# Eight result banks in one ring, the eighth pass without the leading stream's next half, and new turns

**Trace summary.** How to read it: one execution, slowest core, us unless ns; L and a number is a source line. 1 busy time by engine, 2 the same in 40 slices (tenths; PEclk the granted TensorE clock), 3 DMA queues, 4 the chain that set the end, 5 groups by cost and what they waited for, 6 DMA issues and landing times. The chain is left out here.

```text
span 4993.3 us, 97444 instructions
## 1 busy us (share of the span) xinstructions
PE 4078.1 (82%) x38655; PEld 2833.0 (57%) x38655; DVE 3236.5 (65%) x8464; ACT 2059.6 (41%) x4978; POOL 671.0 (13%) x1030
## 2 busy tenths in 40 slices
PE   2688888888888898888888888888888888888883
PEld 1455565656556566656556565555656565555652
DVE  3467767576766757676775767677675767677661
ACT  1245353534435353444435353443535344353530
POOL 1010201102010111101020110102011010102002
PEclk9689889798888889888888988898898988798897
DMA  4000000000000000000000000000000000000013
GB/s 125 1 2 1 7 1 7 1 3 5 1 7 1 6 2 7 2 1 7 1 7 1 6 2 6 2 1 7 1 7 1 4 4 1 7 1 6 2 33 89
DMA packets 70922, 46.81 MB, mean 9 GB/s; under 512 B 13095, under 2 KB 67488, under 8 KB 70226
## 3 DMA queue, kind: packets, MB, share of 16 engines
q1 hardware_dynamic: 65024, 33.82, 2.4%
q0 software_dynamic: 2048, 3.85, 0.3%
q10 hardware_dynamic: 3378, 2.64, 0.2%
HBM read 30.14 MB, written 10.50 MB: 8 GB/s over the span
## 5 line engine op out<-in xcount | busy, mean ns | idle before, releaser
L728 PE MATMUL banks<-scratch 32*128 32x512 f32 x2112 | 584.3, 764 | 74.8 <-ACT scratch L1635 36.2
L838 ACT ACTIVATE scratch<-banks 128x512 f32<-128x512 f32 x528 | 276.5, 600 | 254.6 <-PE banks L762 254.4
L301 ACT ACT_TABLE_LOAD x293 | 375.9, 1283 | 10.1 <-PE banks L1055 4.9
L874 DVE TENSOR_REDUCE scratch<-banks 128x4 f32<-128x512 f32 x528 | 330.0, 683 | 59.5 <-PE banks L728 36.1
L728 PEld LDWEIGHTS banks<-scratch 32*128 32x128 f32 x2112 | 205.3, 214 | 255.6 <-issue 84.8
L1650 ACT ACTIVATE scratch<-scratch,ssm_A 128x256 f32<-128x256 f32 x512 | 229.5, 500 | 264.5 <-DVE scratch L1707 251.9
L1562 PE MATMUL banks<-scratch,w_ident 128*128 128x256 f32 x1024 | 282.6, 399 | 57.0 <-DVE scratch L1713 56.9
L1707 DVE TENSOR_TENSOR_SCAN scratch<-scratch 128x512 f32<-128x512 f32 x256 | 313.2, 1224 | 12.6 <-ACT scratch L1650 5.2
L1846 PE MATMUL banks<-scratch 32*32 32x32 f32 (+1 forms) x11152 | 251.8, 206 | 48.8 <-issue 28.1
L1846 PEld LDWEIGHTS banks<-scratch 32*32 32x32 f32 (+1 forms) x11152 | 219.6, 119 | 101.9 <-issue 73.0
L1192 PE MATMUL banks<-experts,scratch 128*128 128x128 f32 x1792 | 261.3, 294 | 9.1 <-ACT scratch L1228 6.3
(11 more groups left out here) (515 smaller groups left out, 8932.7 us busy)
## 6 DMA issues: line engine op xcount, KB each, us to landing
experts<-in_e_W SPq DMA_DIRECT2D x16, 256.0 KB, 5.4
w_e_W<-in_e_W SPq DMA_DIRECT2D x3, 704.0 KB
expert_in<-scratch SPq DMA_DIRECT2D x1, 2048.0 KB, 14.2
scratch<-expert_in SPq DMA_DIRECT2D x8, 256.0 KB, 4.6
expert_out<-scratch SPq DMA_DIRECT2D x8, 256.0 KB, 2.3
scratch<-residual SPq DMA_DIRECT2D x8, 256.0 KB
out<-scratch SPq DMA_DIRECT2D x8, 256.0 KB
experts<-in_e_w SPq DMA_DIRECT2D x1, 1792.0 KB, 7.8
```

What stands on the lines that cost most here:

```text
L301: act.preload_act_table_set(name)
L728: last = pe.matmul(row_tiles(t), lhs[r, col(s)], rhs[r, s], start=True, stop=letter == "S" and mask is None, skip_group_check=True)
L838: P.give(act.activation(pT[:, s % 2, j, :], t, ACT.Exp), f"{nm}.T{s}{j}")
L874: P.give(dve.tensor_reduce(negm[:, s, NI * j:NI * j + NI], row_tiles(t), X, ALU.max, negate=True), f"{nm}.S{s}{j}")
```

**Starting point.**

| | before |
|---|---|
| median of 3 runs | 4992.15 us (4987.52 to 4992.7) |
| the profiled execution, its own time | 4994.97 us |
| span of its profile | 4993.3 us |
| TensorE matmul (PE) busy | 4078.1 us, 82% |
| VectorE (DVE) busy | 3236.5 us, 65% |
| ScalarE (ACT) busy | 2059.6 us, 41% |
| granted TensorE clock, mean | 0.86 of full speed |
| warming matmuls (line 2354) | 1128, 175.6 us |

**Computes.**

```
x = x + _L0_attn_ref(_layernorm(x, axis=-1), ...)                       # L0_delta
x = x + _L0_xattn_ref(_layernorm(x, axis=-1), ctx_1024, ctx_1024, ...)  # L0_cross
x = x + _L0_ffn_ref(_layernorm(x, axis=-1), ...)                        # L0_ffn
x = x + _L1_attn_ref(_layernorm(x, axis=-1), ...)                       # L1_attn
x = x + _L1_xattn_ref(_layernorm(x, axis=-1), ctx_1024, ...)            # L1_mix
x = x + _L1_ffn_ref(_layernorm(x, axis=-1), ...)                        # L1_moe, 8 experts, all computed
x = x + _L2_attn_ref(_layernorm(x, axis=-1), ...)                       # L2_attn
x = x + _L2_xattn_ref(_layernorm(x, axis=-1), ctx_1024, ctx_1024, mask_BxSxS2_if1, ...)  # L2_cross
x = x + _L2_ffn_ref(_layernorm(x, axis=-1), ...)                        # L2_moe, 14 experts, all computed
x = x + _L3_attn_ref(_layernorm(x, axis=-1), ...)                       # L3_mamba, a selective scan
x = x + _L3_xattn_ref(_layernorm(x, axis=-1), ctx_1024, mask_BxS2_bk0, ...)  # L3_cross
x = x + _L3_ffn_ref(_layernorm(x, axis=-1), ...)                        # L3_moe, 8 experts, 512 places each
return x
```

**Change tried.** All eight banks are now one ring. A sum that takes long to complete (the output of L1_moe and the scan's sum in L3_mamba) is opened with `hold=True`: its bank is passed over by the ring until it is closed. All other results, the outputs to the residual among them, take the next bank. The loop now has seven rounds, and a separate stretch "last" is the eighth pass: in it stream 1 does only L2_attn to L3_moe, and nothing is loaded for a next group; the padding sequences are gone from the inputs. The turns of the rounds are new (872 letters for TensorE where there were 945; 68 of them "w" where there were 141), and the last stretch has its own (720 for TensorE, 100 of them "w").

```diff
--- before.py
+++ after.py
@@ -45,7 +45,7 @@
 CAP = B * L // E3
 LOT3 = 4
 LOTC = min(16, NGROUPS * STREAMS * G)
-RING_BANKS = 8 - STREAMS
+RING_BANKS = 8
 DS = 16
 
 SCALE16 = float(DH) ** -0.5
@@ -63,28 +63,48 @@
 FIRST = [r[0] != "L0_delta" for r in ROUND]
 TURN = [1, 0]
 TURNS = [
...
+]
+LAST_TURNS = [
...
 ]
 LENGTHS = 4
 EXP, SILU, GELU, LN = "exp_and_others", "silu_and_others", "gelu_and_others", "natural_log"
@@ -136,7 +156,7 @@
     w = {}
     cont = np.ascontiguousarray
     for n, m in (("x", "x"), ("ctx", "ctx_1024"), ("mask", "mask_BxSxS2_if1"), ("key_pad", "mask_BxS2_bk0")):
-        w[n] = np.concatenate([a[m], a[m][0:G * STREAMS]])
+        w[n] = a[m]
     for n in ("Wq", "Wk", "Wv", "Wb", "Wo"):
         w["d_" + n] = a["L0_attn_" + n]
     w["d_Wb_wide"] = cont(np.repeat(a["L0_attn_Wb"], DELTA_D, axis=1))
@@ -232,12 +252,20 @@
     def __init__(self, banks, filled, emptied):
         self.banks, self.filled, self.emptied = banks, filled, emptied
         self.place, self.turns, self.width, self.next = {}, [0] * 8, {}, 0
-
-    def open(self, pe, name, bank=None, width=N):
-
-        if bank is None:
-            bank = self.next
+        self.held = {}
+
+    def ahead(self):
+
+        while self.next in self.held.values():
             self.next = (self.next + 1) % RING_BANKS
+        return self.next
+
+    def open(self, pe, name, hold=False, width=N):
+
+        bank = self.ahead()
+        self.next = (bank + 1) % RING_BANKS
+        if hold:
+            self.held[name] = bank
         turn = self.turns[bank]
         self.turns[bank] += 1
         assert name not in self.place, name
@@ -253,6 +281,7 @@
     def close(self, ins, name):
 
         ins.then_inc(self.filled[self.place[name][0]], 1)
+        self.held.pop(name, None)
 
     def take(self, eng, name):
 
@@ -524,7 +553,6 @@
             s_in, s_out, s_ctx = sem(f"group{u}_loaded"), sem(f"group{u}_stored"), sem(f"context{u}_loaded")
             def program(P, part):
                 stacks, norms = {}, {}
-                ACC = RING_BANKS + u
                 ctx = f"{u}.ctx"
 
                 shared = {}
@@ -789,7 +817,7 @@
                             if 1 <= step <= G:
                                 yield from turned(step - 1)
                         yield
-                        t = P.open(pe, nm + ".y", ACC)
+                        t = P.open(pe, nm + ".y")
                         if bias_out:
                             bias_row(pe, t, W[w + "bo"][:])
                         for s in range(G):
...
@@ -1078,7 +1106,7 @@
                                 last.then_inc(ev(f"{u}.down"), 1)
                             return last
 
-                        acc = P.open(pe, nm + ".y", ACC)
+                        acc = P.open(pe, nm + ".y", hold=True)
                         for n in range(len(chunks) + 1):
                             yield
                             if n < len(chunks):
...
@@ -1549,7 +1577,7 @@
                             P.close(pe.matmul(t, W["s_dt"][:, c * 128:(c + 1) * 128], dtr[0:2 * DS, c, :],
                                               start=True, stop=True), f"{nm}.dt{c}")
 
-                        total = P.open(pe, nm + ".sum", ACC, width=2 * N)
+                        total = P.open(pe, nm + ".sum", hold=True, width=2 * N)
 
                         def add_up(k):
 
...
@@ -2279,7 +2307,8 @@
                     "L3_cross": lambda: cross3(f"{u}x3"),
                     "L3_moe": lambda: moe3(f"{u}e3"),
                 }
-                order = ROUND[u] if part == "round" else ROUND[u][ROUND[u].index("L0_delta"):] if FIRST[u] else []
+                start = ROUND[u].index("L0_delta") if FIRST[u] else len(SECTIONS)
+                order = {"first": ROUND[u][start:], "round": ROUND[u], "last": ROUND[u][:start]}[part]
                 sections = {name: makers[name]() for name in order}
                 at_v = TURN[u]
                 x_d, c_d, m_d = (a.rearrange("(g u s) t f -> u g t s f", u=STREAMS, s=G)[at_v]
@@ -2320,7 +2349,8 @@
                             yield
                         if name == "L3_moe" and engine == 4:
                             yield from stored(args[0], args[1])
-                            load(args[0], args[1] + 1)
+                            if part == "round":
+                                load(args[0], args[1] + 1)
                             yield
 
                 def landed(sp):
@@ -2348,7 +2378,7 @@
 
         def warm(pe, P):
 
-            bank = P.next
+            bank = P.ahead()
             if P.turns[bank]:
                 pe.wait_ge(P.emptied[bank], P.turns[bank])
             pe.matmul(banks[:, bank, 0:N].rearrange("p (s f) -> p s f", s=G), ident_bf[:], spread(ident_bf[:], G),
@@ -2373,7 +2403,7 @@
         def stretch(part, g):
 
             P = Psum(banks, filled, emptied)
-            turns = TURNS if part == "round" else [""] * 5
+            turns = {"first": [""] * 5, "round": TURNS, "last": LAST_TURNS}[part]
             tables.now = None
             groups = [make(P, part) for make in streams]
             with nc.Block() as block:
@@ -2399,15 +2429,17 @@
                         for load, _, _, _ in groups:
                             load(sp, 0)
                     in_turns(turns[4], P, groups, 4, sp, g)
-                    for _, landed, _, _ in groups:
-                        landed(sp)
+                    if part != "last":
+                        for _, landed, _, _ in groups:
+                            landed(sp)
 
             clear(turn_sems(groups))
             nc.all_engine_barrier()
 
         stretch("first", None)
-        with nc.Fori(0, NGROUPS) as g:
+        with nc.Fori(0, NGROUPS - 1) as g:
             stretch("round", g)
+        stretch("last", NGROUPS - 1)
 
         if "L3_moe" not in SECTIONS:
             return
```

More of the change, by code:

```diff
@@ L65 @@
 TURNS = [
[L66 to L85, removed]
@@ L86 @@
-    ("110001000010100010011010000000011001101100111111001111011001011111110000111100"),
-    ("111000"),
+    ("111ww0001000100110110001111000111wwwwwww11011111110000010000000011000100000001111111111110011011001011100100"
+     "001000110101111110111111111111111111111111111110111001110011110111111111001111001001111110100000011111111010"
+     "00111110000000110111wwwwwwwwww111001000111111110111101111wwwwwww11110000111111110011110111001001111111000000"
+     "0000000110111100wwww10100110001100000000000111001100100011101100110000110100000000011000000100000100000000ww"
+     "w0wwww000000110011100110000wwwwwwwwww0000100000000111w011110000011011100011111000000111000000111111111011101"
+     "001111100100011100000001110100000000110000000000000000000000000001000000000000011011100000001110000000100111"
+     "10000000001111100110000000110000111111101000000011w000111100000000010000000011ww0000110000000010101111101111"
+     "1001111001100000111000000000011010001111111110wwwwwwwwwwwwww1111111111www11111111111111111111111111111111111"
+     "11111111"),
@@ new lines @@
+    ("111000110001000000101111100111100000000011000110000011111110011110000000000001101111111011111111101110111111"
+     "111001110110011101111111001000111111010001101111111110100110011100100010111001000111010000110000000001100100"
+     "100101110000110001000000011111000110010111000010000110111011000011101000011111111111111111000001100000011101"
+     "000000100000000010001000000001100000000111100000001100110000000100011100001010101111000110111010001101110111"
+     "11110011100000011001101111111111111111"),
@@ new lines @@
+    ("110010111111000000111111111001100000000011000000000000110110000001001100000011111111111111100000011111010101"
+     "010010110100100010010111001100001000000011111111001111100101011011110010111011101011011110101111110001000000"
+     "001111111111001001010101010011010111000111011011000111100010100100001000010000000100001000000000000011111001"
+     "110011101011011111101011111111000000100000111111001111111001000110101110001010101011100100000110101101110001"
+     "100000111111111110000000000011000000000111100100000011100010001010010000001010000111010111101110011000000011"
+     "000011000011000111011110111111111111111111111111"),
@@ new lines @@
+    ("110010000000001110000001110000000110111100111111001111011100011111110000101110"),
+    ("111000"),
+]
+LAST_TURNS = [
+    ("111ww0001100000110111111000110010011111110000001110000000000000000000110010010000001000011001111111111111101"
+     "00111000110011101111000000000000000000000ww01111111001100001110111111100110011110000000000000000000011www011"
+     "111100111111011111111100000100011011wwwwww000000000110000000000000000000000000000000000000000001110011111111"
+     "00101100000000000000000000011111wwwwwww01111100w1001110010000000000000000001110111100w1000000011110000000011"
+     "11111000000001000000001100000000000011000000000000000011111101wwwwwwwwwwww1000000011111110000000111111110w10"
```

(13 more changed lines are left out.)

**Outcome.** New time over old: 0.953, so faster.

The changed kernel takes 4757.19 us (median of 4 runs, 4740.58 to 4775.36) where the kernel before took 4992.42 in the same comparison: the ratio is 0.953, with a 95% interval of 0.9488 to 0.9571. That is 235 us less.

The account below looks back on a forecast made before the run. The prediction took TensorE to bound the rounds. From 4992 us it subtracted 128 for the last pass and 28 for the seven rounds, giving 4836 us, with a range of 4770 to 4890.

Parts of the forecast that it names:

- The eighth pass: Last pass: dropping the leading stream's unread half (L0 to L1_moe) takes it from 583 to 455 us, saving 128 us.
- The share: TensorE's busy share in the last pass: 0.84 before; 371 us of work would take 455 us, not 441.
- the work that goes: TensorE work of the unread half in the last pass: estimated 120 of 491 us, leaving 371 us.
- The rounds: Seven rounds, each with two more banks and 73 fewer warming matmuls: 4 us saved per round, 28 in all.
- The warming matmuls: In each of seven rounds, 73 fewer: about 10 us of TensorE work goes, much of it from time idle anyway.
- The rival: New turns stall in-order engines or fewer warming matmuls lower the clock: seven rounds 25 us longer each, about 5039 us; chance of slower 0.03.

**Why the prediction was right in one term and far off in the other.**

**The main cause.** The forecast was 4836 us (4770 to 4890); the kernel took 4757. The change gained 235 us (ratio 0.953) from two sources of like size: the eighth pass without the leading stream's unread half, 108 us by timed runs, and the ring with its new turns, 127 us over eight rounds. Of these 127, the ring of eight banks alone, with the old turns, gave 75 by the medians of the runs and 65 by the measured ratio (0.9869). The rest, about 50 us, came with the new turns and the shorter time for which the change holds a bank; the runs do not divide it.

**The eighth pass, forecast at 128 us.** The argument was that about a quarter of the round's TensorE work goes, 120 of 491 us, and that what stays runs at a slightly lower busy share (371 of 455 us, 0.82, after 0.84) because stream 0 walks the last half with less beside it. Right in kind, a little large: the pass went from 588 to 470 us in the traces, 118 us, and putting the eighth round back cost 108 us. The share came out as forecast, 385 / 470 = 0.82. The term that was too large is the work that goes: TensorE is still busy for 385 us, where 371 was forecast. This excess of 10 to 20 us hid a part of what the other term lacked.

**The rounds, forecast at 4 us each, 28 in all.** This step failed: a round became 15 us shorter in the traces, and all that lies ahead of the eighth pass 109 us. The sentence was that few of the listed TensorE waits are plainly on a bank. It counted waits by idle time, and a large part of the bank waits was not in the idle time, which stayed at 515 and 514 us in rounds 2 to 7. The score products come in groups of four, each of 32 rows and into a bank of its own. When the first has started and the third waits for a bank, the trace shows TensorE busy with the first, and then with the third on its own. With the ring alone put into the old kernel, their busy time in six rounds fell from 429 to 363 us with the same 1536 products, and a round from 574.0 to 562.2 us. The opposite test agrees: with all four banks waited for ahead of each group in the old kernel, the busy time of these products fell by 26 us per round, the idle time ahead of them rose by 29, and the kernel became 1% slower. That wait had been there all along.

The Trainium skill, "Perfetto Trace Analysis", section "Identifying the Most-Contended Engine", says that matmul busy share is not a good measure of how close a kernel is to its roofline. The traces agree, though by waits that look busy and not for the reason given there, that pipelined instructions look smaller: busy share was 82% before and 81% after, while 235 us went. The Trainium skill, "Perfetto Trace Analysis", section "Matmul Optimizations", advises to see that all eight PSUM banks are used; here the two banks that had been kept aside were worth 65 to 75 us of 4992.

**The warming matmuls.** The forecast was that much of the 10 us of warming work taken out per round would come from time that was idle anyway. Right: striking all 141 of them (20 us of busy time per round) out of the old kernel gave 20 us over the whole run, with the granted clock 0.84 instead of 0.86; striking the remaining 68 out of the changed kernel gave nothing (4762 against 4757 us). Striking all of them with the ring of eight and the old turns gave 32 us (4917 to 4885). So the thinner warming may hold up to about 32 of the 52 us that the turns added to the ring. The other 20 or so would fall to the order of the pieces, or to the shorter time for which the change holds a bank; neither was tried by itself, and 20 us is hardly clear of the noise of these two runs.

**The rival, that new turns or a lower clock would make the rounds longer,** did not occur: the clock went from 0.86 to 0.85 in rounds 2 to 7, and each got 15 us shorter.

**What to carry to other kernels.**

Where matmuls overlap in groups, look for buffer waits inside the busy time: compare the span of a group with the time of one, and move the buffer waits ahead of the group for one look, so that they show as idle. A bank kept aside for a sum that is open for a short part of the time is a bank taken from everybody; pass over it only while it is open. When a loop's last pass computes something that nobody reads, the busy time that goes, divided by the busy share of the loop, is a price on the high side: here (491 - 385) / 0.84 = 126 us, where 108 to 118 were measured.

**What the runs showed of the hardware.**

Four 32-row score products that follow each other without a wait start 6 to 7 ns apart. By the modelled ends most of such groups in the trace of before (94% of 126 in rounds 2 to 7) end after 0.61 to 0.71 us, about as long as a single product takes (0.58 us at least, 0.69 in the median); the others take up to 1.24 us, where one product alone takes up to 1.22. A group in the kernel before whose starts came 0.53, 0.06 and 0.53 us apart took 1.72 us. The Trainium skill, "TensorE: Matmul & The Clock Gate", section "Part 3: Packing small matmuls — row/col tiling", gives starts about 4 ns apart for such tiles; the trace here has 6 to 7.

Warming was worth little here: with none in the old kernel the granted clock over rounds 2 to 7 fell only from 0.86 to 0.84 and the time still fell by 0.4%.
